# Two attention stages whose batch loops are written out in the instruction stream, or run as counted loops of the engines

**Profiler page.** One profiled execution on the slowest core, in us unless ns is written; L12 is line 12 of the kernel. 1 busy time (PEld: TensorE's weight loads), 2 busy tenths in 40 slices (PEclk: granted clock), 3 DMA queues, 4 the chain that ended last, 5 costly groups with the idle time before them and its releaser, 6 DMA issues. The chain is left out here.

```text
span 4396.1 us, 73213 instructions
## 1 busy us (share of the span) xinstructions
PE 4091.0 (93%) x26955; PEld 2930.5 (67%) x26988; DVE 2771.0 (63%) x6291; ACT 2799.0 (64%) x4880; POOL 826.0 (19%) x727
## 2 busy tenths in 40 slices
PE   7897999999889999999999999789999999989799
PEld 6654454454467777777777777547888888865467
DVE  7655888888465656565656565465555555548656
ACT  6523667767356667676767666537777777756456
POOL 2100000000000000000000000006777777751100
PEclk9898999999899999999999999889999999988899
DMA  2101433221100000000000000100000000000100
GB/s 67 44 1 30 76 45 49 38 43 20 44 13 1 12 12 1 12 1 12 1 12 4 9 1 1 42 16 8 8 9 8 9 1 1 1 9 1 40 3 8
DMA packets 79677, 78.97 MB, mean 18 GB/s; under 512 B 10372, under 2 KB 72996, under 8 KB 78220
## 3 DMA queue, kind: packets, MB, share of 16 engines
q1 hardware_dynamic: 74860, 67.97, 7.4%
q10 hardware_dynamic: 4464, 6.30, 0.4%
HBM read 51.31 MB, written 4.19 MB: 13 GB/s over the span
## 5 line engine op out<-in xcount | busy, mean ns | idle before, releaser
L2439 POOL TENSOR_TENSOR L3a_p_lo<-L3a_wq,L3a_p_hi 128x512 fp32r<-128x512 f32 (+1 forms) x480 | 621.3, 1305 | 264.0 <-ACT L3a_p_hi L2389 256.4
L1287 DVE CUSTOM_DVE_ANT_0 L2a_sc<-L2a_score,L2a_mask_n 128x804 f32<-128x804 f32 x512 | 498.9, 991 | 223.1 <-issue 196.4
L1190 ACT ACTIVATE L2a_pt<-L2a_ring 128x512 f32<-128x512 f32 x768 | 431.1, 598 | 174.5 <-PE L2a_ring L1076 169.9
L631 ACT ACTIVATE L1a_work<-L1a_ring 128x1024 f32<-128x1024 f32 x416 | 412.8, 1026 | 162.6 <-PE L1a_ring L449 162.3
L752 DVE TENSOR_REDUCE L1a_mx<-L1a_ring 128x2 f32<-128x1024 f32 x384 | 456.4, 1222 | 57.3 <-PE L1a_ring L468 52.2
L1076 PE MATMUL L2a_ring<-L2a_ident,L2a_sc 128*128 128x128 f32 x3072 | 437.1, 280 | 5.9 <-ACT L2a_sc L1175 1.9
L1175 ACT ACTIVATE L2a_sc<-L2a_sc,L2a_nb 128x1608 f32<-128x1608 f32 x256 | 417.3, 1632 | 0.7 <-DVE L2a_nb L1292 0.7
L2527 DVE TENSOR_REDUCE L3a_mx<-L3a_ring 128x1 f32<-128x402 f32 (+2 forms) x640 | 316.5, 538 | 144.6 <-PE L3a_ring L2241 137.1
L1076 PEld LDWEIGHTS L2a_ring<-L2a_ident,L2a_sc 128*128 128x128 f32 x3072 | 343.6, 142 | 79.7 <-issue 42.1
L2388 ACT ACTIVATE L3a_wq<-L3a_ring 128x512 f32<-128x512 f32 (+1 forms) x480 | 283.5, 591 | 159.2 <-PE L3a_ring L2163 102.2
L1091 PE MATMUL L2a_res<-L2a_pt,L2a_v 128*64 128x256 f32 (+1 forms) x3328 | 373.4, 381 | 1.7 <-ACT L2a_pt L1190 1.7
(11 more groups left out here) (749 smaller groups left out, 9067.0 us busy)
## 6 DMA issues: line engine op xcount, KB each, us to landing
L1a_keys<-L1a_k_hi SPq DMA_DIRECT2D x224, 52.0 KB
L1a_cx<-in_ctx SPq DMA_DIRECT2D x8, 768.0 KB
L2a_cx<-in_ctx SPq DMA_DIRECT2D x8, 768.0 KB
L1a_keys<-L1a_k_lo SPq DMA_DIRECT2D x112, 52.0 KB
L0a_cx<-in_ctx SPq DMA_DIRECT2D x16, 320.0 KB, 3.7
L3a_cx<-in_ctx SPq DMA_DIRECT2D x16, 320.0 KB, 3.4
L2a_mask_u<-in_mask SPq DMA_DIRECT2D x16, 200.1 KB, 4.7
L1a_scr_q<-L1a_keys SPq DMA_DIRECT2D x3, 1024.0 KB
```

The lines of the kernel that those rows point to most:

```text
L631: act.activation(probs[:, (par * NU + u) % c.PS, :, :], ring[tile][:, :, :], ACT.Exp).then_inc(tile_free[tile], 1)
L1190: ins = act.activation(pt[:, t:t + 4, g // 3, q], bank[:, :].rearrange("p (t q) -> p t q", t=4), ACT.Copy)
L1287: dve.tensor_tensor_reduce(sc[:, two, e, w].rearrange("p (k j) -> p k j", k=2), score[e][:, :, 0:CH], mask_n[:, r % 2, w].rearrange("p (k ...
L2439: pool.tensor_tensor(p_lo[0:r, at % PL, 0:W], probs[0:r, at % 2, 0:W], p_hi[0:r, at % PH, 0:W].bitcast(F32), ALU.subtract).then_inc(part_o ...
```

**Starting point.**

| | us |
|---|---|
| median of 3 runs | 4394.02 |
| the profiled execution, its own time | 4397.88 |
| its span in the trace | 4396.1 |
| PE busy | 4091.0 (93%) |
| PEld busy | 2930.5 (67%) |
| ACT busy | 2799.0 (64%) |
| DVE busy | 2771.0 (63%) |
| first to last score matmul (L468) of L1a | 433.4 to 1087.7 |
| first to last transpose (L1076) of L2a | 1254.1 to 2809.5 |

**Reference program.**

```python
x = x + _L0_xattn_ref(...)
x = x + _L0_ffn_ref(...)
x = x + _L1_xattn_ref(_layernorm(x), ctx_1024, ctx_1024, ...)      # stage L1a
x = x + _L1_ffn_ref(...)
x = x + _L2_xattn_ref(_layernorm(x), ctx_1024, mask, ...)          # stage L2a
x = x + _L2_ffn_ref(...)
x = x + _L3_xattn_ref(...)
x = x + _L3_ffn_ref(...)

def _L1_xattn_ref(query, key, value, ...):       # H = 16, HEAD_DIM = 8
    q, k, v = query @ Wq + bq, key @ Wk + bk, value @ Wv + bv
    scores = einsum('bqhd,bkhd->bhqk', q, k) / sqrt(8)
    return einsum('bhqk,bkhd->bqhd', softmax(scores), v).reshape(...) @ Wo + bo

def _L2_xattn_ref(inputs_q, inputs_kv, mask, ...):   # H = 16, HD = 64
    q, k, v = inputs_q @ Wq + bq, inputs_kv @ Wk + bk, inputs_kv @ Wv + bv
    attn = einsum('bqhd,bkhd->bhqk', q / sqrt(64), k)
    attn = softmax(where(mask, attn, -1e30))
    return einsum('bhqk,bkhd->bqhd', attn, v).reshape(...) @ Wo + bo
```

**Change tried.**

`run_bodies` writes out bodies -1, 0, 7 and 8, and runs bodies 1 to 6 as a loop of three turns, two bodies to a turn, so that the parity of the buffers stays a constant. `Fori` is a loop that the engine itself runs: its program holds the two bodies once, a counter sits in a register, the engine jumps back at the end of a turn, and semaphore counts and addresses that depend on `b` are worked out in registers. All four engines that call `run_bodies` (PE, ACT, DVE in both stages, POOL in L1a) get such a loop of their own. SyncE's programs get one as well: two turns in L1a, six in L2a. The work, its order, the buffers and the semaphores are as before.

```diff
@@ -174,8 +174,13 @@
             if off in offs and kind in steps:
                 steps[kind](b + off, (par + off) % 2, n)
 
-    for b in range(-1, B + 1):
-        body(b, b % 2, [off for off in (-1, 0, 1) if 0 <= b + off < B])
+    body(-1, 1, (1,))
+    body(0, 0, (0, 1))
+    with eng.Fori(0, (B - 2) // 2) as i:
+        body(i * 2 + 1, 1, (-1, 0, 1))
+        body(i * 2 + 2, 0, (-1, 0, 1))
+    body(B - 1, 1, (-1, 0))
+    body(B, 0, (-1,))
 
 
 class HeadsPlan:
@@ -363,9 +368,15 @@
                 at = slice(32 * r + 3 * c.DH, 32 * r + 32)
                 sp.dma_start(keys[at, 1, :, :].bitcast(F32), keys[at, 0, :, :].bitcast(F32)).then_inc(const_in, 16)
             prepare(1, 1)
-            for n in range(2, B):
-                prepare(n, n % 2, more=n < B - 1)
-                store(n - 2)
+            with sp.Fori(0, (B - 4) // 2) as i:
+                prepare(i * 2 + 2, 0)
+                store(i * 2)
+                prepare(i * 2 + 3, 1)
+                store(i * 2 + 1)
+            prepare(B - 2, 0)
+            store(B - 4)
+            prepare(B - 1, 1, more=False)
+            store(B - 3)
             store(B - 2)
             store(B - 1)
             if x_out:
@@ -1008,7 +1019,7 @@
             load_tail(0)
             held.clear_old(sp)
             load(1)
-            for n in range(B - 2):
+            with sp.Fori(0, B - 2) as n:
                 load(n + 2)
                 store(n)
             store(B - 2)
```

**Estimate beforehand.** The prediction took TensorE to set the time in both stages and added idle time: 4394 + 11 (TensorE's jumps) + 5 (other engines' jumps) + 8 (register arithmetic) = 4418 us, range 4399 to 4465.

**Outcome.** The kernel now needs 0.59% more time.

With the loops the kernel takes 4422.34 us, the median of four runs (4413.14 to 4423.12), against 4394.91 us before (four runs, 4392.76 to 4397.88): the ratio is 1.0059, with a 95% interval of 1.0047 to 1.0072. It is slower by 27 us, or 0.6%. The traced execution of the changed kernel has a span of 4414.0 us, at the lower end of its runs, against 4396.1 us in the trace before, so the trace holds 18 us of the loss.

The account below looks back on a forecast made before the run.

Parts of the forecast that it names:

- TensorE's jumps: Both stages: about 5 jumps back on TensorE, each loading its target from memory for 2.2 to 2.3 us; 11 us.
- the other engines' jumps: DVE and ACT stall at their own jumps, at other moments; they have slack, and 5 us reaches TensorE.
- register arithmetic: Ahead of each wait in the rolled part: mostly hidden behind matmul groups, estimated at 0.5% of 1670 us, 8 us.
- TensorE bounds both stages: L1a and L2a: TensorE sets the time, busy 97.38 us of 100 in L1a and 96.08 to 99.61 in L2a.
- Code loading stalls the written-out program: Rival: the written-out program's code loading stalls engines now and goes away; 4380 us at best; faster by over 0.2%, chance 0.09.
- TensorE's idle time before: Before the change, TensorE has only 1 to 4 us idle per 100 in all, limiting any gain to 4380 us.
- the 4380 us named for the best case: Whole kernel: the best time if code-loading stalls go away, given TensorE's 1 to 4 us idle per 100.

**Why the prediction held, and which of its steps missed.**

The prediction said 4418 us, slower by 24 us, as 11 us for TensorE's jumps, 5 us for the other engines' jumps and 8 us for register arithmetic. Measured were 4422.34 us. The direction and the range held; the terms did not, and that they added up to nearly the right time is luck.

The main cause is that a taken jump to the head of a long loop waits for its code. TensorE's taken jumps lasted 3.4 to 3.9 us, the same jump not taken 0.08 us, and when the loops of all engines but SyncE announced their back jump at the head of the turn, with nothing else changed, they lasted 0.35 to 0.40 us and the kernel took 4398.19 us against 4396.24 before. At each taken jump a 16 KB block of TensorE's code starts about 1 us after the jump does. The Trainium skill, page "Runtime: NRT & Kernel Launch", section "Instruction fetch mechanics", says that a taken branch to a target outside the two pages of code that an engine holds must load it before it goes on; the trace agrees, with 2.6 to 3.9 us for the long bodies and 0.2 to 0.3 us for the short ones of GpSimd and SyncE. The same page says that kernels therefore prefer to be unrolled; here the loop with the announced jump was as fast as the written-out one.

Point by point:

- TensorE bounds both stages: right. It was busy 96 to 99.6 us of 100 before, and four idle times put on it, 9.3 us in all, came out as 11 us at the end.
- A jump back must load its target, about five jumps on TensorE at 2.2 us each, 11 us: the mechanism was right; the sum was near the idle time, and both factors were off. Four were taken, since three turns jump back twice; each left TensorE's matmuls idle for about 3.0 us, 12.0 us in all. The 2.2 us came from the fastest data transfer in the trace, which was too short for a jump. With the clock that follows, TensorE's jumps alone cost 18 us (4414.12 against 4396.24).
- The other engines' jumps come at other moments, and slack leaves 5 us of them: wrong as a mechanism. Rolled without TensorE, the other engines cost 13 us (4410.22 against 4396.81). In L1a all three engines jumped within 0.4 us of each other; in L2a VectorE jumped 2.8 us after TensorE. Their stalls overlap with TensorE's: the stretches around the jumps took 20.3 us longer with TensorE's loops alone, 19.1 us with the others' alone and 20.6 to 23.7 us with both. What the others add in the whole, 1 to 9 us by the medians, does not speak against the size of 5 us.
- Register arithmetic ahead of each wait, 8 us: wrong, it cost nothing that could be measured. Written-out bodies with the semaphore counts of bodies 1 to 6 taken from registers ran 3500 more instructions and measured a ratio of 0.9994 (0.9981 to 1.0008). With the loops, the 1300 weight loads between the jumps of L1a took within 0.12 us of their old time, in two traces; the 2600 between the jumps of L2a took 0.4 and 2.2 us longer.
- Left out by the prediction: the clock. The four stretches around the jumps took 23.7 us longer in the trace, 12.0 us of it idle. Behind the first jump TensorE's clock was at 1.2 GHz for 13.7 us, and the 30 us there held 201 matmuls instead of 237. Behind all four jumps it was at 1.2 GHz for 27.3 us in that trace, where it had been at 2.4 GHz before; at half speed that costs an estimated 14 us at most, which covers the other half. Idle time of TensorE alone brings a part of this: behind three of four waits of 2.3 us in the written-out kernel the clock was low for 3.4 us each, and the waits cost 11 us (7 to 18) for 9.3 us of idle time. With TensorE's loops alone it was low for up to 10.2 us behind one jump. What sets how long the clock stays low is open.
- Code loading stalls the written-out program, so loops might be faster: this did not happen. The loops fetched 9 and 34 blocks of code more, and the stretches between the jumps did not get shorter. TensorE's idle time before, given as 1 to 4 us per 100, was 0.4 to 3.9, and the 4380 us named for the best case follows from no sum.

**What to carry to other kernels.**

Price a loop by its taken jumps on each engine whose body is long: about 3 us of idle time each here, 5 to 7 us each with the low clock behind it (19 to 27 us for four), and nearly nothing for a body of 8 to 140 instructions (0.2 to 0.3 us), for a jump not taken, or for semaphore counts in registers. Engines that feed each other closely end their turns at nearly the same time: their stalls overlap, and their slack did not hide them here. Announce the back jump (`hint_back_edge`) before deciding that a batch loop must be written out.

**What the runs showed of the hardware that was not expected.**

An announced jump on TensorE lasted 0.35 to 0.40 us against 3.35 to 3.85 us without. Announced and not taken, it was followed once, in L2a, by 1.8 us in which TensorE had nothing to do. A compare-and-branch that is not taken took 0.08 us on TensorE and 0.04 to 0.06 us on the others; the Trainium skill, page "Advanced Engine Details and Errata", section "Control Flow Timing", has about 108 ns for it, and the measurement is shorter. Idle time of nearly equal length, 2.3 us by a wait and 2.8 us by a jump at which VectorE and ScalarE stood still too, was followed by 3.4 us and by 13.7 us of low clock at the same place in L1a. That the other engines' standing still makes the difference is not shown: with TensorE's loops alone, 2.7 us of idle time at the second jump of L1a were followed by 10.2 us of low clock.
